# The first attention with two batches stacked on the partitions, and its last product with the weights stationary

### What is the reference?

```python
h = jnp.where((x != 0)[..., None], jnp.take(W.T, x, axis=0), 0)      # 16 x 512 x 64
# h = h + attention(layernorm(h)):
Q, K, V = xn @ Wq.T, xn @ Wk.T, xn @ Wv.T
scores = einsum('bqd,bkd->bqk', Q, K) / sqrt(64)
attn = softmax(scores, axis=1)                                       # over the queries q
h = h + einsum('bqk,bkd->bqd', attn, V)
h = h + moe(layernorm(h)); h = h + attention1(layernorm(h)); h = h + ffn(layernorm(h))
```

### What does the change do?

Both batches of a pair lie on the 128 partitions together: one transpose turns 128 tokens of both at once, one mixed product takes a block-diagonal 128x128 matrix, one product gives the values of both. The scores of one batch contract over its 64 partitions. The last product has the exponentials stationary (128x128) and the values moving (64 columns), so that it comes out tokens first, with no copy and no transposes behind it. The embedding's mask and its place in `hidden` go from DVE and ACT to POOL, as does the addition of epsilon; the copy of the sum into `hidden` on POOL falls away. The loops are unrolled, and the order is changed on every engine: scores of the next pair ahead of the last product of this one. The powers now have 8 columns in one instruction. `mix_qk` and `wv0T` lie in a part of `heads`. The core of the diff, old lines cut:

```diff
+            def gather(n):
+                v = n % 2
+                if n >= 2:
+                    pool.wait_ge(embedded, n - 1)
+                nc.gpsimd.tensor_copy(ids[v][:, :], t["token_ids"][:, n * TILES:(n + 1) * TILES]).then_inc(ids_ready, 1)
+                pool.wait_ge(ids_ready, n)
+                for j in range(TILES):                                   # 8
+                    nc.gpsimd.indirect_dma_start(out=rows[v][:, j, :], ...).then_inc(gathered[v], 16)
+            def embed(n):
+                if n:
+                    pool.wait_ge(gathered[n % 2], (n + 1) // 2 * 16 * TILES)
+                nc.gpsimd.tensor_tensor(tiles_of(t["hidden"], n), rows[n % 2][:, :, :],
+                                        spread(not_pad[:, n * TILES:(n + 1) * TILES], D), ALU.mult).then_inc(embedded, 1)
+            def reciprocal_root(k, ready, done, n):
+                pool.wait_ge(ready, n + 1)
+                nc.gpsimd.tensor_scalar(var_eps[k][:, :], mean_var[k][:, :, 1], EPS, None, ALU.add).then_inc(eps_added[k], 1)
+                pool.wait_ge(eps_added[k], n + 1)
+                nc.gpsimd.tensor_tensor(rstd[k][:, :], var_eps[k][:, :], t["minus_half"][:, :], ALU.pow).then_inc(done, 1)
+            pool.wait_ge(masked_pads, 1)
+            embed(0)
+            gather(1)
+            reciprocal_root(0, var1, rstd1, 0)
+            embed(1)
+            gather(2)
+            reciprocal_root(0, var1, rstd1, 1)
+            for n in range(PAIRS):
+                if n >= 1:
+                    reciprocal_root(1, var2, rstd2, n - 1)
+                if n + 2 < PAIRS:
+                    embed(n + 2)
+                if n + 3 < PAIRS:
+                    gather(n + 3)
+                if n >= 1:
+                    save_normed(n - 1)
+                if n + 2 < PAIRS:
+                    reciprocal_root(0, var1, rstd1, n + 2)
...
         @block.vector
+            def norm1(n):
+                dve.wait_ge(rstd1, n + 1)
+                if n:
+                    dve.wait_ge(xT_ps, n)
+                normalise(0, xn, tiles_of(t["hidden"], n)).then_inc(xn_ready, 1)
...
+            stats1(0)
+            norm1(0)
+            stats1(1)
+            maxima(0, 0)
+            maxima(0, 1)
+            for n in range(PAIRS):
+                if n + 1 < PAIRS:
+                    norm1(n + 1)
+                maxima(n, 2)
+                maxima(n, 3)
+                if n:
+                    add_outputs(n - 1)
+                    stats2(n - 1)                                        # releases rstd2 on POOL
+                if n + 1 < PAIRS:
+                    maxima(n + 1, 0)
+                scale_values(n)
+                if n:
+                    norm2(n - 1)
+                if n + 1 < PAIRS:
+                    maxima(n + 1, 1)
+                if n + 2 < PAIRS:
+                    stats1(n + 2)
...
         @block.tensor
+            def score(n, k):
+                for u in range(2):
+                    ours = slice(u * D, (u + 1) * D)
+                    ...
+                    nc.tensor.matmul(ps_sc[u][k % 2][:, :], xT[n % 2][ours, k * P:(k + 1) * P], mixT[n % 2][ours, :],
+                                     start=True, stop=True).then_inc(score_ps[u], 1)
+            def apply(n):
+                ...
+                for j in range(T):
+                    for u in range(2):
+                        for k in range(T):
+                            last = nc.tensor.matmul(ps_pv[:, j * P + u * D:j * P + (u + 1) * D],
+                                                    weights[n % 2][:, u, k, j * P:(j + 1) * P], values[:, u, k, :],
+                                                    start=(k == 0), stop=(k == T - 1))
...
+            for n in range(PAIRS):
+                if n + 1 < PAIRS:
+                    tokens(n + 1)                                        # waits for xn_ready of norm1(n + 1)
+                score(n, 2)
+                score(n, 3)
+                if n + 1 < PAIRS:
+                    mix(n + 1)
+                    score(n + 1, 0)
+                    score(n + 1, 1)
+                apply(n)
+                if n:
+                    second_features(n - 1)
+                if n + 1 < PAIRS:
+                    project_values(n + 1)
```

More of the change, by code:

```diff
@@ L68, in tower @@
         t["ones_row"] = sb("ones_row", [1, P])
-        t["minus_half"] = sb("minus_half", [P, T])
+        t["minus_half"] = sb("minus_half", [P, 2 * T])
         t["token_ids"] = sb("token_ids", [P, NT], I32)
         t["gathered_rows"] = sb("gathered_rows", [P, 2 * T, D])
-        t["mix_qk"] = sb("mix_qk", [P, D])
-        t["wv0T"] = sb("wv0T", [P, D])
+        t["mix_qk"] = t["heads"][:, 4 * T * S:4 * T * S + P]
+        t["wv0T"] = t["heads"][:, 4 * T * S + P:4 * T * S + 2 * P]
         t["token_sums"] = sb("token_sums", [D, B])
@@ L196, in _ @@
             act.wait_ge(mixed, 1)
-            nc.scalar.activation(t["mix_qk"][0:D, :], ps_mix[:, :], ACT.Copy, scale=D ** -0.5).then_inc(copied, 1)
+            nc.scalar.activation(t["mix_qk"][0:D, 0:D], ps_mix[:, :], ACT.Copy, scale=D ** -0.5).then_inc(copied, 1)
+            nc.scalar.activation(t["mix_qk"][D:P, D:P], ps_mix[:, :], ACT.Copy, scale=D ** -0.5).then_inc(copied, 1)
             act.wait_ge(mixed, 2)
             nc.scalar.activation(t["w_vm"][:, :, HD:VM], ps_mem[:, :, :], ACT.Copy).then_inc(copied, 1)
-            act.wait_ge(copied, 2)
+            act.wait_ge(copied, 3)
         @block.vector
         def _(dve):
-            nc.vector.memset(t["mix_qk"][D:P, :], 0.0)
+            nc.vector.memset(t["mix_qk"][0:D, D:P], 0.0)
+            nc.vector.memset(t["mix_qk"][D:P, 0:D], 0.0)
             nc.vector.memset(t["normedT"][D:P, :], 0.0).then_inc(scaled, 1)
@@ L222, in attention0, with ps @@
 def attention0(nc, a, t):
+    TILES = 2 * T
     with phase(nc) as (ctx, take):
         def sb(name, shape, dt=F32):
-            return [ctx.enter_context(nc.sbuf_tensor(f"a_{name}{u}", shape, dt)) for u in range(2)]
-        def ps(name, shape):
-            return [ctx.enter_context(nc.psum_tensor(f"a_{name}{u}", shape, F32)) for u in range(2)]
+            return ctx.enter_context(nc.sbuf_tensor("a_" + name, shape, dt))
+        def ps(name):
+            return ctx.enter_context(nc.psum_tensor("a_" + name, [P, S], F32))
@@ L235, in sem @@
         def sem(name):
[L236 to L268, removed]
+            return take(nc.alloc_semaphore("a_" + name))
@@ new lines, in attention0 @@
+        ids = [sb(f"ids{v}", [P, TILES], I32) for v in range(2)]
+        rows = [t["gathered_rows"], sb("rows1", [P, TILES, D])]
+        not_pad = sb("not_pad", [P, NT])
+        stats = [sb(f"stats{k}", [P, TILES, 6]) for k in range(2)]
+        mean_var = [sb(f"mean_var{k}", [P, TILES, 2]) for k in range(2)]
+        var_eps = [sb(f"var_eps{k}", [P, TILES]) for k in range(2)]
+        rstd = [sb(f"rstd{k}", [P, TILES]) for k in range(2)]
+        xn, x2 = sb("xn", [P, T, 2, D]), sb("x2", [P, T, 2, D])
@@ new lines, in attention0 @@
+        xT, mixT = [sb(f"xT{v}", [P, S]) for v in range(2)], [sb(f"mixT{v}", [P, S]) for v in range(2)]
+        neg_max = sb("neg_max", [P, 2, T])
+        weight_sum = [sb(f"weight_sum{v}", [P, 2, T]) for v in range(2)]
+        inv_sum = sb("inv_sum", [P, 2, T])
+        weights = [t["heads"][:, v * TILES * S:(v + 1) * TILES * S].rearrange("p (u k q) -> p u k q", u=2, k=T)
+                   for v in range(2)]
+        values = sb("values", [P, 2, T, D])
+        ps_x, ps_v, ps_pv, ps_o = ps("ps_x"), ps("ps_v"), ps("ps_pv"), ps("ps_o")
@@ new lines, in attention0 @@
+        ps_sc = [[ps(f"ps_sc{u}_{k}") for k in range(2)] for u in range(2)]
+        masked_pads, ids_ready, embedded = sem("masked_pads"), sem("ids_ready"), sem("embedded")
+        gathered = [sem(f"gathered{v}") for v in range(2)]
+        eps_added = [sem(f"eps_added{k}") for k in range(2)]
+        var1, rstd1, xn_ready, var2, rstd2, x2_ready = (sem("var1"), sem("rstd1"), sem("xn_ready"), sem("var2"),
+                                                        sem("rstd2"), sem("x2_ready"))
+        xT_ps, xT_sb, mix_ps, mix_sb, v_ps, v_ready = (sem("xT_ps"), sem("xT_sb"), sem("mix_ps"), sem("mix_sb"),
+                                                       sem("v_ps"), sem("v_ready"))
@@ L269, in attention0, with tiles_of @@
+        score_ps, max_ready, exp_ready = ([sem(f"{name}{u}") for u in range(2)]
+                                          for name in ("score_ps", "max_ready", "exp_ready"))
+        o_ps, h_added, x2T_ps, x2T_sb = sem("o_ps"), sem("h_added"), sem("x2T_ps"), sem("x2T_sb")
+        x2_saved = sem("x2_saved")
+        chain = sem("chain")
         block = ctx.enter_context(nc.Block())
+        def tiles_of(x, n):
+            return x[:, n * TILES:(n + 1) * TILES, :]
         @block.gpsimd
         def _(pool):
[L273 to L280, removed]
-                    nc.gpsimd.indirect_dma_start(
```

(279 more changed lines are left out.)

54 lines of the change are left out of this document (3 added, 51 removed).

### What does the profiler show before the change?

One profiled execution on the slowest core, in us unless ns is written; L12 is line 12 of the kernel. 1 busy time (PEld: TensorE's weight loads), 2 busy tenths in 40 slices (PEclk: granted clock), 3 DMA queues, 4 the chain that ended last, 5 costly groups with the idle time before them and its releaser, 6 DMA issues. The chain is left out here.

```text
span 2637.2 us, 50155 instructions
## 1 busy us (share of the span) xinstructions
PE 2133.8 (81%) x11578; PEld 1251.9 (47%) x11578; DVE 2400.4 (91%) x9032; ACT 1777.9 (67%) x3324; POOL 1848.6 (70%) x2848
## 2 busy tenths in 40 slices
PE   6884757888888888888888888888888888888787
PEld 2431324555555555555555555555555555554444
DVE  6672969999999999999999999999999999999554
ACT  3442327777777777777777777777777777777455
POOL 4550437777777777777777777777777777777333
PEclk9996879999999999999999999999999999999799
DMA  1000100000000000000000000000000000000121
GB/s 30 10 11 8 21 12 8 10 10 10 10 11 11 10 10 10 10 10 10 10 10 12 10 10 10 10 10 10 10 10 10 12 10 10 10 10 8 41 71 50
DMA packets 58185, 36.48 MB, mean 14 GB/s; under 512 B 37960, under 2 KB 48588, under 8 KB 58157
## 3 DMA queue, kind: packets, MB, share of 16 engines
q1 hardware_dynamic: 55235, 33.53, 5.5%
q0 software_dynamic: 2048, 2.10, 0.4%
q10 hardware_dynamic: 874, 0.55, 0.1%
HBM read 13.87 MB, written 2.10 MB: 6 GB/s over the span
## 5 line engine op out<-in xcount | busy, mean ns | idle before, releaser
L994 PE MATMUL c_ps_o<-c_expT,c_vals 128*33 128x128 f32 x5120 | 657.1, 276 | 325.8 <-ACT c_expT L1096 318.8
L994 PEld LDWEIGHTS c_ps_o<-c_expT,c_vals 128*33 128x33 f32 x5120 | 519.9, 111 | 612.6 <-ACT c_expT L1096 586.9
L1086 ACT ACTIVATE c_masked<-c_scores,c_shift 128x516 f32<-128x516 f32 x512 | 370.6, 724 | 426.5 <-POOL c_shift L1165 426.5
L1172 POOL TENSOR_TENSOR c_masked<-c_scores,c_masked 128x516 f32<-128x516 f32 x512 | 655.7, 1281 | 3.1 <-ACT c_masked L1086 3.1
L975 PE MATMUL c_ps_s<-c_kT,c_qT 128*128 128x512 f32 x1024 | 552.4, 622 | 9.9 <-ACT c_kT L1058 1.3
L1244 DVE MATCH_REPLACE8 c_left<-c_largest,c_left 128x274 f32<-128x274 f32 x1024 | 446.3, 436 | 0.0
L1246 DVE MAX8 c_largest<-c_left 128x8 f32<-128x274 f32 x1024 | 445.2, 435 | 0.0
L1159 POOL TENSOR_TENSOR c_lesser<-c_both,c_greater 128x258 int32<-128x258 int32 x512 | 376.0, 734 | 67.9 <-DVE c_greater L1207 2.4
L1091 ACT ACTIVATE c_masked<-c_masked,c_shift 128x516 f32<-128x516 f32 x512 | 370.9, 724 | 40.9 <-POOL c_masked L1172 40.8
L1165 POOL TENSOR_TENSOR c_shift<-c_largest,c_factors 128x2 f32<-128x2 f32 x512 | 152.2, 297 | 325.0 <-DVE c_largest L1248 324.9
L1096 ACT ACTIVATE c_expT<-c_ps_t 128x640 f32<-128x640 f32 x512 | 357.6, 698 | 4.7 <-PE c_ps_t L984 4.7
(11 more groups left out here) (187 smaller groups left out, 2800.9 us busy)
## 6 DMA issues: line engine op xcount, KB each, us to landing
c_x_in<-normedT SPq DMA_DIRECT2D x128, 128.0 KB
d_w_routed<-in_w_routed SPq DMA_DIRECT2D x64, 129.0 KB, 2.0
c_w_qk<-w_qk SPq DMA_DIRECT2D x128, 16.2 KB
c_vals<-mem_v SPq DMA_DIRECT2D x128, 0.5 KB
out<-d_result SPq DMA_DIRECT2D x8, 256.0 KB, 2.6
c_w_vm<-w_vm SPq DMA_DIRECT2D x64, 18.3 KB
e_w<-in_w_b SPq DMA_DIRECT2D x32, 32.5 KB, 1.8
e_w<-in_L_ffn_W SPq DMA_DIRECT2D x32, 32.0 KB, 2.0
```

Source lines behind the costliest of these rows:

```text
L994: last = nc.tensor.matmul(ps_o[0:HV, j * P:(j + 1) * P], vals[u][:, c, :], expT[j % 2][:, c, :], start=(c == 0), stop=(c == T))
L1086: nc.scalar.activation(masked[j % 2][:, :], scores[u][:, j, :], ACT.Relu, scale=-STEEP, bias=shift[:, j, 1:2]).then_inc(dropped, 1)
L1172: nc.gpsimd.tensor_tensor(masked[j % 2][:, :], scores[u][:, j, :], masked[j % 2][:, :], ALU.subtract) \
```

### What were the times without the change?

| | |
|---|---|
| time, median of 3 runs | 2639.52 us (2638.92 to 2639.76) |
| the profiled execution's own time | 2639.0 us |
| its span | 2637.2 us |
| mean granted TensorE clock | 0.974 |
| busy over the span: PE / DVE / ACT / POOL | 81% / 91% / 67% / 70% |

### What was predicted before the run?

The prediction took VectorE/TensorE (10 us) and POOL (17.4 us) in series to bound the first attention: 27 us in four turns, then about 21 us. With the slower start, some 17 us more gave 2655 us, range 2638 to 2669.

### What happened to the run time?

The edit cost 0.92% of the run time.

The changed kernel took 2665.21 us (median of 4 runs, 2657.8 to 2666.22) against 2639.64 us (4 runs): the ratio is 1.0092, 95% interval 1.008 to 1.0104. It is slower by about 26 us. The profiled execution is the shortest of the four, 2657.8 us with a span of 2656.0 us, so its rows show some 19 us of the loss, not all.

A forecast was written before the change was run, and what follows sets the result against it.

The forecast's parts named there:

- The loop through GpSimd: First attention: gathers on POOL stand between second norm's power and next pair's first-norm power, so VectorE/TensorE and POOL parts run in series.
- Its size: A turn in the four turns that gather fully: 10 us on VectorE and TensorE plus 17.4 us on POOL, given as 27 us.
- The powers: POOL's part of a turn: two powers of 8 columns with their additions, 2.2 us each if the power goes by columns.
- the embedding: POOL's part of a turn: the embedding step, 1.3 us.
- the transposes and four scores: VectorE and TensorE part of a turn: transposes and four scores, 4.2 us.
- The last maximum, addition and statistics: VectorE and TensorE part of a turn, after the scores: about 3.8 us.
- The start: Start of the first attention: one gather of 11 us before the first power, another before the second.
- The later turns: First attention's turns after the four that gather fully: they fall to about 21 us.
- the price of the last product: Last product on TensorE: 32 matmuls in two passes of the shape that took 1.10/8 us a pass, 8.8 us.
- The other side: Gathers and powers overlap VectorE's part, TensorE sets turns of about 21 us: about 2632 us; faster by over 0.2% had 0.17.
- 17 us for the stage: First attention, from score start to score start: some 17 us more, hence about 2655 us.

### Why was the prediction right?

**The main cause.** The change is slower because GpSimd's eight gathers, 10 us in order, stand between the two powers that VectorE waits for, and because the last product in its new form runs mostly at half clock, 12 to 14 us instead of the 7.36 us that it takes at full clock. The gathers put 11.9 us on the start of the stage and hold four turns at 24.6 to 26.0 us, where a turn took about 23.9 us before; the half clock holds the turn at 23.7 us even without them, and makes the last product of the stage, which nothing overlaps, 6.9 us longer. With the gathers moved behind the powers alone the kernel took 2645.9 us, with the gathers left out 2637.0 us, with the old form of the product alone 2650.4 us, with the gathers moved and the old form 2624.0 us; before the change it was 2639.6 us, after it 2665.2 us.

**The loop through GpSimd: right.** The prediction said that VectorE's part and GpSimd's part run in series. The trace after shows both halves, 15.9 and 9.3 us in one such turn, and an idle 8.4 us on VectorE in each of the four turns with gathers. Moving the gathers behind the powers shrank that wait to 2.1 us.

**Its size: 27 us forecast, 24.6 to 26.0 measured.** Nearly every term was high. The powers were taken as 2.2 us with their additions and took 2.0; the embedding 1.04, not 1.3. The largest miss was the transposes and four scores: 4.2 us forecast, 2.6 us at their shortest. The eight score passes took 1.99 us, where the rate of before gives 3.6. The sixteen score passes of a turn before took 7.13 us, 0.45 us each; here it is 0.25. A single pass lasts 0.59 us in both traces, so they now overlap more; that fits passes of the two batches, which contract over different halves of the partitions, running side by side. The Trainium skill's page "TensorEngine Tiling (Array Packing)", section "Theoretical Speedup", states up to 2 times for a contraction of at most 64 rows; the trace agrees, with 1.8 times. The last maximum, addition and statistics were a little low, 3.8 us against 4.1, because VectorE's maxima now trail the scores. The turns grew to 26.0 us as the scores behind the wait slowed to 3.25 us, at a clock of 0.60.

**The start: right.** A gather of 11 us in front of the first power and another in front of the second were forecast. The first last product started 16.4 us later, and with the gathers left out 11.9 of these were gone. The other 4.5 us go with the new order: the next pair's transposes, mixed product and first scores now come ahead of that product, and the first turn behind it is shorter, 16.8 us against 23.3.

**The later turns: wrong, and here the failed step is the price of the last product.** The prediction took 8.8 us for it from passes of the same shape in a stretch at full clock, and let the turns fall to 21 us once the gathers end. At full clock it is even less, 7.36 us. But the rows that gave the price were short stretches among longer matmuls, and nothing in them speaks for the clock of a stretch of 64 such passes. Measured, the last two turns took 25.3 and 22.1 us between products, and the end of the stage, where nothing overlaps a last product of 13.91 us, took 6.4 us more than before. That the clock and not the work makes the difference is seen within one execution, of the kernel with the gathers moved: 18.3 us from the one product at full clock to the next, 23.7 us from the others. A whole stage at full clock would not keep 18.3 us: with the old form and the gathers moved, the turns were 20 us, again by a loop through the gathers.

**The clock goes with the product's form, and partly with waits.** With the 8.4 us wait for GpSimd gone and the new form kept, the products still ran at 0.50 to 0.61 but for one in each execution. With the old form and that wait gone, five of eight ran at 1.00 and the others at 0.67 to 0.77. With the old form and the wait, four of eight ran at 1.00, and the scores behind the wait slowed. The records show TensorE busy from end to end in the last products at either clock. Why the clock falls in the new form isn't shown: no run separates its passes of 64 columns from the weight load in front of each. The Trainium skill's page "TensorE: Matmul & The Clock Gate", section "LDWEIGHTS (loading the stationary operand)", gives P / 1.2 ns for a load of P columns, about 107 ns for 128; by that, 64 loads come to 6.8 us, an estimate. At full clock the trace is near it: the 64 passes, each with such a load, took 7.36 us, or 115 ns apiece, and the weight loads were busy for 7.22 us of it. At 0.50 the trace differs: they took 217 ns apiece, twice the page's figure.

**The other side.** The forecast's strongest rival was that gathers and powers overlap VectorE, TensorE sets turns of 21 us, and the time is 2632 us. Moving the gathers made just that overlap, and gave 2645.9 us: the turns were 23.7 us, by the clock.

So the mechanism of the forecast was right, but that 2655 us came near the measured time is in part luck: the four turns with gathers were put 7.6 us too long in sum, the last two turns 5.4 us and the end 6.4 us too short. The prediction adds 17 us for the stage without showing the sum; in the profiled execution it was 20.5 us. What isn't settled is why three of the four runs took 2665 to 2666 us and the profiled one 2657.8; one more product or stretch at half clock would fit, and their mean granted clock is a little lower, 0.951 to 0.953 against 0.954, but no trace of a longer run is at hand.

### What carries over to other kernels?

When an engine does both long issues and the short steps that others wait for, draw the loop through it: what stands between the two short steps is paid in every turn, however idle that engine looks on average (GpSimd was busy 53% of the time from 87 to 162 us). Price a reshaped matmul at both clocks, not only by its passes at full clock; look at the granted clock in the windows of the operation itself. And where removing one limit gains little, remove the next one too before the idea is given up: with both edits, which take the last product back to its old form, the stacked batches were worth 15 us against the kernel before.

### What did the runs show of the hardware?

- With the values stationary, the 16 passes of the last product took 5.42 us, although the batches were issued one after the other; before the change the same 16 passes took 7.05 us. The two batches now write different halves of the partitions. In the middle of the product the weight loads start two and three at a time, where before and after that they come singly, 0.43 us apart: that fits passes of the second batch starting beside the last ones of the first.
- A power on GpSimd took 1.05 us for 4 columns and 1.67 us for 8, a small addition 0.24 us: one power of 8 columns is cheaper than two of 4, by 0.43 us.
